# Attention and post-norm kernel: stack loads on two queues, the first batch in another order, and a two-instruction layer norm at a batch's end

### What does this kernel compute?

```python
q, k, v = (_heads(hs @ W.T + b) for W, b in ((Wq, bq), (Wk, bk), (Wv, bv)))
scores = einsum('bhqd,bhkd->bhqk', q, k) * SCALE
eq, ek = _heads(hs @ Weq.T + beq), _heads(hs @ Wek.T + bek)
decay = exp(-DECAY * abs(pos[:, None] - pos[None, :]))
esc = einsum('bhqd,bhkd->bhqk', eq, ek) * SCALE * decay
attn = softmax(scores + ENT * esc)
sup = einsum('bhsd,hod->bhso', v, mix_w) + mix_b
mixed = v + SUP * a * cos(p) * sup + SUP * a * sin(p) * roll(sup, 1)   # a, p from sigmoid and tanh of hs
ctx = einsum('bhqk,bhkd->bhqd', attn, mixed)
res = hs + ctx @ Wo.T + bo
y = (res - mean(res)) * rsqrt(var(res) + EPS) * ln_g + ln_b
x = layernorm(hs + y)          # as the reference computes it, with hs the layer's input
x_q = (x.astype(bf16) / s_in).astype(float8_e4m3fn)
k_q = (kernel / s_k).astype(float8_e4m3fn)
out = layernorm(x + ((x_q @ k_q) * (s_in * s_k)).astype(bf16) + bias)
```

### What does the change do?

The change has four pieces. Stack loads are split over the queues of SP (rows of kind 0, the plain keys) and ACT (rows of kind 1). `parts` becomes two buffers, one for each side. The first batch is reordered: the first stack is loaded whole, the second half's stores wait for it, `place_maxima(0, 0)` comes right after the stores of parts 2 and 3, and the late constants move from SP to ACT, apart from `hs`. At a batch's end, the first layer norm's normalisation, scale and shift are two DVE instructions a tile in place of one on DVE and two whole-batch instructions on POOL; and the quantisation has 7 steps in place of 9.

```diff
-        parts = sb("parts", [P, 3, 2, S], bf16)
+        parts_all = sb("parts", [P, 2, 3, 2, S], bf16)
+        parts = [parts_all[:, i, :, :, :] for i in range(2)]
...
+        def load_rows(eng, kind, b, g):
+            for side, stack in ((1, Kst), (0, Qst)):
+                eng.dma_start(stack[kind * 64:kind * 64 + ROWS, g, :, :, :]..., stacked[b, side, g, kind]...)
+        def load_plain(eng, b, g):
+            load_rows(eng, 0, b, g)
+            eng.dma_start(Kp[0:ROWS, g % 2, :, :], stacked[b, 1, g, 0, :, :, :, 0, :]...)
...
@@ SP, first batch
-            take(in_rest, hsT_sb[:, S:B * S], hsT[:, S:B * S])      # third of the rest
+            take(in_rest, hsT_sb[:, S:B * S], hsT[:, S:B * S])      # last of the rest
...
-            load_rows(sp, Qst, 0, 0, 0, FIRST, first_in)
-            load_rows(sp, Qst, 0, 0, 0, SECOND, stacks_in[0])
+            sp.wait_ge(const_set, 7)
+            load_plain(sp, 0, 0)
             sp.wait_ge(early_split, 6)
+            sp.wait_ge(stacks_in[0], 16 * FIRST_LOADS)
             for k in range(2):
                 for part in range(MP):
                     store_part(sp, parts_early[k], 0, k, part, (1,), early_stored[1])
...
             load_stacks(0, 1)
             store_parts(0, 2)
             store_parts(0, 3)
-            load_stacks(0, 2)
-            sp.wait_ge(v_mixed, 5)
-            take_late()
...
                     place_maxima(b, c)
-                    if not (first and c == 0) and not (last and c >= 2):
+                    if not (last and c >= 2):
                         load_stacks(b, c + 2)
+                    if first and c == 0:
+                        sp.wait_ge(v_mixed, 5)
+                        for h_ in range(2):
+                            take(in_late, hs_sb[:, h_ * 8:h_ * 8 + 8, :], ...)
@@ ACT
             def cast_hi(b, k):
                 hold(act, faced_ready, piece(b, k))
-                hold(act, parts_stored, 16 * STORES * (4 * b + (k - 2)))
-                nc.scalar.activation(parts[:, 0, :, :], faced[:, :, :], ACT.Copy)
+                hold(act, parts_stored[k % 2], 16 * STORES * (2 * b + (k // 2 - 1)))
+                nc.scalar.activation(parts[k % 2][:, 0, :, :], faced[:, :, :], ACT.Copy)
...
+            load_rows(nc.scalar, 1, 0, 1)
+            for dst, src in (kern, s_in, s_k, wo, bo, ln_g, ln_b, fbias):
+                nc.scalar.dma_start(dst, src).then_inc(in_late, 16)
+            def load_tangled(b, c):
+                bb, g = (b, c) if c < NG else (b + 1, c - NG)
+                hold_apart(act, st_ready, 64 * b + 16 * (c - 3))
+                for side in range(2):
+                    hold_apart(act, parts_stored[side], stored(bb, g))
+                load_rows(nc.scalar, 1, bb, g)
...
                                 exps(b, c - (k < 0), k % 16 // 4, k % 4)
+                            if (t, j) == (0, 1) and not (last and c >= 2):
+                                load_tangled(b, c + 2)
@@ POOL
-                if slot == 9:
-                    nc.gpsimd.tensor_tensor(x1[:, :, :], x1[:, :, :], rows(g_sb), ALU.mult)
-                    nc.gpsimd.tensor_tensor(x1[:, :, :], x1[:, :, :], hs_b[:, :, :], ALU.add)
...
-            for step in range(3):
-                split(0, 2, step)
-            split(0, 3, 0)
+            for k in (2, 3):
+                for step in range(3):
+                    split(0, k, step)
...
-            split(0, 3, 1)
-            split(0, 3, 2)
@@ DVE
-                        ins = v.tensor_tensor(t1, a, a, ALU.mult)
-                        ins = v.tensor_scalar(t1, t1, 448.0 ** 2, 3e38, ALU.is_gt, ALU.mult)
-                        ins = v.tensor_scalar(t1, t1, 3e38, 0.0, ALU.mult, ALU.mult)
+                        ins = v.tensor_scalar(t1, a, OVER, 0.0, ALU.mult, ALU.mult)
...
-                if here == (8, 2):
-                    normalize(x1, x1, 9, 4)
+                if here == (7, 4):
+                    for t in range(NT):   # (x - mean) * ln_g
+                        step(v.scalar_tensor_tensor(out=x1[:, t, :], in0=x1[:, t, :], scalar=mv[:, t, 0:1],
+                                                    in1=g_sb[:, :], op0=ALU.subtract, op1=ALU.mult), False)
+                if here == (9, 0):
+                    for t in range(NT):   # * rstd + (hs + ln_b)
+                        step(v.scalar_tensor_tensor(out=x1[:, t, :], in0=x1[:, t, :], scalar=rstd[:, t:t + 1],
+                                                    in1=hs_b[:, t, :], op0=ALU.mult, op1=ALU.add), False)
...
-                            if (t, j) == (0, 0):
+                            if (t, j) == (0, 3):
                                 copy_maxima(b, c)
```

More of the change, by code:

```diff
@@ L25 @@
 NEG = -3.0e38
+OVER = 1.125 * 2.0 ** 119
 ONE_TWICE = 1.0 + 0x3F80 / 2.0 ** 23
@@ L175, in attention_block @@
         ones_set = sem("ones_set")
-        first_in = sem("first_in")
         early_ready = sem("early_ready")
@@ L188, in attention_block @@
         parts_ready = sem("parts_ready")
-        parts_stored = sem("parts_stored")
+        parts_stored = [sem("parts_stored0"), sem("parts_stored1")]
         stacks_in = [sem(f"stacks_in{i}") for i in range(NG)]
@@ L222, in attention_block @@
         MAXIMA_AT = (0, 2)
-        PE_C, DVE_C, POOL_C, ACT_C = 4, 47, 10, 5
+        PE_C, DVE_C, POOL_C, ACT_C = 4, 49, 8, 5
         NORMED_AT, OUTPUT_AT, QUANTIZED_AT, FFN_AT = (3, 2), (6, 1), (13, 3), (14, 1)
@@ L259, in attention_block @@
         LOADS, FIRST_LOADS, STORES = 6, 5, 12
-        FIRST, SECOND, ALL = slice(0, 2), slice(2, 4), slice(0, 4)
         def store_part(eng, what, b, k, part, halves, s):
@@ L271, in store_part, with stored @@
                         .then_inc(s, 16)
[L273 to L283, removed]
+        def load_rows(eng, kind, b, g):
+            for side, stack in ((1, Kst), (0, Qst)):
+                eng.dma_start(stack[kind * 64:kind * 64 + ROWS, g, :, :, :].rearrange("p j f n -> p (j f n)"),
+                              stacked[b, side, g, kind].rearrange("t d j f n -> (t d) (j f n)")).then_inc(stacks_in[g], 16)
+        def load_plain(eng, b, g):
+            load_rows(eng, 0, b, g)
+            eng.dma_start(Kp[0:ROWS, g % 2, :, :],
+                          stacked[b, 1, g, 0, :, :, :, 0, :].rearrange("t d j n -> (t d) j n")).then_inc(stacks_in[g], 16)
+        def stored(bb, g):
+            return 16 * STORES * (2 * bb + g // 2)
         def clear_maxima(eng, g):
@@ L317, in _ @@
             take(in_rest, id_sb[:, :], ident)
[L319 to L329, removed]
+            take(in_rest, hsT_sb[:, S:B * S], hsT[:, S:B * S])
             def store_parts(b, k):
@@ L334, in store_parts @@
                     hold_apart(sp, ready, piece(b, k))
-                    store_part(sp, parts, b, k, part, (0, 1), parts_stored)
+                    store_part(sp, parts[k % 2], b, k, part, (0, 1), parts_stored[k % 2])
             def load_stacks(b, c):
@@ L341, in load_stacks @@
                 hold_apart(sp, s_ready, 64 * b + 16 * (c - 1))
-                if isinstance(bb, int) and bb == 0 and g < 2:
+                if isinstance(bb, int) and (bb, g) == (0, 1):
                     sp.wait_ge(early_stored[1], 16 * STORES)
                 else:
[L345 to L348, removed]
+                    for side in range(2):
+                        hold_apart(sp, parts_stored[side], stored(bb, g))
+                load_plain(sp, bb, g)
                 clear_maxima(sp, g)
@@ L395, in body @@
                     place_maxima(b, c)
-                    if not (first and c == 0) and not (last and c >= 2):
+                    if not (last and c >= 2):
                         load_stacks(b, c + 2)
+                    if first and c == 0:
+                        sp.wait_ge(v_mixed, 5)
+                        for h_ in range(2):
+                            take(in_late, hs_sb[:, h_ * 8:h_ * 8 + 8, :],
+                                 hs.rearrange("(i p) d -> p i d", p=P)[:, h_ * 8:h_ * 8 + 8, :])
                     if not last:
@@ L424, in entangled @@
                 if isinstance(b, int) and (b, c, t) == (0, 0, 0):
-                    pe.wait_ge(first_in, 16 * 5)
                     pe.wait_ge(stacks_in[0], 16 * FIRST_LOADS)
@@ L523, in ending @@
                 if (slot, i) == QUANTIZED_AT:
-                    after_dve(33)
+                    after_dve(35)
                     for t in range(NT):
@@ L631, in cast_hi @@
                 hold(act, faced_ready, piece(b, k))
-                hold(act, parts_stored, 16 * STORES * (4 * b + (k - 2)))
-                nc.scalar.activation(parts[:, 0, :, :], faced[:, :, :], ACT.Copy).then_inc(hi_ready, 1)
+                hold(act, parts_stored[k % 2], 16 * STORES * (2 * b + (k // 2 - 1)))
+                nc.scalar.activation(parts[k % 2][:, 0, :, :], faced[:, :, :], ACT.Copy).then_inc(hi_ready, 1)
             def cast_mid(b, k):
                 hold(act, left_ready, piece(b, k))
```

(92 more changed lines are left out.)

### Where does the old version spend its time?

How to read it: one execution, slowest core, us unless ns; L and a number is a source line. 1 busy time by engine, 2 the same in 40 slices (tenths; PEclk the granted TensorE clock), 3 DMA queues, 4 the chain that set the end, 5 groups by cost and what they waited for, 6 DMA issues and landing times. The chain is left out here.

```text
span 453.6 us, 8915 instructions
## 1 busy us (share of the span) xinstructions
PE 320.7 (71%) x2564; PEld 189.7 (42%) x2564; DVE 326.8 (72%) x916; ACT 207.8 (46%) x349; POOL 168.4 (37%) x140
## 2 busy tenths in 40 slices
PE   3536650598989798887685989887569897979301
PEld 1334420354555455554252556444335554534200
DVE  4629990389968677789867777897878787985353
ACT  1440020366657374656362567555343554568111
POOL 9461085164643472455223434481132001203121
PEclk9758965599999899999977899998696999999655
DMA  7989779569688596868643769694755563000000
GB/s 175 213 202 210 193 178 166 138 145 204 134 199 145 160 188 176 220 118 202 127 106 95 132 170 174 172 204 98 117 135 98 87 107 56 4 4 0 25 0 23
DMA packets 32560, 60.10 MB, mean 132 GB/s; under 512 B 7695, under 2 KB 16271, under 8 KB 29583
## 3 DMA queue, kind: packets, MB, share of 16 engines
q1 hardware_dynamic: 31432, 57.73, 58.7%
q10 hardware_dynamic: 1088, 1.90, 1.9%
HBM read 32.54 MB, written 26.21 MB: 130 GB/s over the span
## 5 line engine op out<-in xcount | busy, mean ns | idle before, releaser
L1011 DVE CUSTOM_DVE_ANT_0 R_sb<-SB,fixed 128x512 f32<-128x512 f32 x256 | 168.8, 688 | 64.2 <-PE SB L450 26.9
L643 ACT ACTIVATE PT<-ST 128x512 f32<-128x512 f32 x248 | 143.5, 598 | 148.2 <-PE ST L474 109.0
L468 PE MATMUL ST<-id_sb,R_sb 128*128 128x128 f32 x248 | 74.4, 300 | 19.0 <-DMA Qst<-mrows 18.2
L445 PE MATMUL SB<-Kp,Qst 128*128 128x128 bf16 x256 | 60.0, 234 | 35.9 <-DVE mx L1011 34.2
L485 PE MATMUL CB<-PT,Vst 128*32 128x512 f32 x512 | 70.5, 624 | 0.2 <-ACT PT L643 0.2
L450 PE MATMUL SB<-Kst,Qst 128*128 128x384 bf16 (+2 forms) x192 | 57.0, 298 | 0.0
L469 PE MATMUL ST<-Qst,ones 128*128 128x128 bf16 x248 | 56.6, 228 | 0.0
L770 POOL TENSOR_TENSOR faced<-faced,parts 128x1024 f32<-128x1024 f32 x14 | 30.0, 2139 | 66.6 <-ACT parts L633 66.5
L447 PE MATMUL SB<-Kst,Qst 128*128 128x128 bf16 (+2 forms) x192 | 54.6, 285 | 0.0
L471 PE MATMUL ST<-Qst,Kst 128*128 128x384 bf16 (+2 forms) x186 | 53.7, 289 | 0.0
L474 PE MATMUL ST<-Qst,Kst 128*128 128x128 bf16 (+2 forms) x186 | 52.9, 284 | 0.0
(11 more groups left out here) (150 smaller groups left out, 483.1 us busy)
## 6 DMA issues: line engine op xcount, KB each, us to landing
Kst<-stacked SPq DMA_DIRECT2D x30, 384.0 KB
Qst<-stacked SPq DMA_DIRECT2D x30, 384.0 KB
stacked<-parts SPq DMA_DIRECT2D x56, 192.0 KB, 5.3
stacked<-parts SPq DMA_DIRECT2D x56, 128.0 KB, 2.3
stacked<-parts SPq DMA_DIRECT2D x56, 64.0 KB, 1.7
Kp<-stacked SPq DMA_DIRECT2D x15, 192.0 KB
stacked<-R_sb SPq DMA_DIRECT2D x8, 192.0 KB, 5.6
hs_sb<-in_hs SPq DMA_DIRECT2D x2, 512.0 KB, 8.5
```

Of the source, the lines that this page charges most:

```text
L445: s = mm(bank[:, 0:P], Qst[:, g, j, 0, tile], Kp[:, g % 2, j, tile], start=True, stop=True)
L468: mm(bank[:, tile], scored(g % 2, GH * t + j, P), id_sb[:, :], start=True, stop=False, is_transpose=True)
L643: nc.scalar.activation(PT[:, t % 2, j, :], turned_bank(b, c, 4 * t + j)[:, :], ACT.Exp).then_inc(exp_ready, 1)
L1011: v.tensor_tensor_reduce(out=scored(g % 2, i), in0=score_bank(i)[:, :], in1=fixed(j), scale=1.0, scalar=NEG, op0=ALU.add, op1=ALU.max, acc ...
```

### How fast was the old version?

| quantity | before |
|---|---|
| time, median of 3 runs | 458.62 us (453.08 to 459.12) |
| profiled execution: time / span | 455.54 us / 453.6 us |
| mean granted TensorE clock, share of full speed | 0.87 |
| busy: PE / DVE / ACT / POOL | 71% / 72% / 46% / 37% |
| DMA moved, mean rate | 60.10 MB, 132 GB/s |
| queue of SP (q1) / of ACT (q10), share of 16 engines | 58.7% / 1.9% |

### Faster or slower?

The edit saved 3.5% of the run time.

| quantity | before | after |
|---|---|---|
| time, median | 458.83 us (453.08 to 459.12, 4 runs) | 440.67 us (437.40 to 443.65, 4 runs) |
| ratio to before, 95% interval | 1 | 0.9646 [0.9587, 0.9705] |
| profiled execution: time / span | 455.54 / 453.6 us | 438.43 / 436.5 us |
| busy: PE / DVE / ACT / POOL | 71 / 72 / 46 / 37% | 75 / 75 / 47 / 36% |
| queue of SP / of ACT, share of 16 engines | 58.7 / 1.9% | 49.0 / 17.0% |

A forecast was written before the change was run, and what follows sets the result against it. The prediction took the first batch's long wait for the maxima and the last batch's serial ending to bound the kernel. It summed 458.6 - 13 - 3.7 + 2 = 443.9, about 444 us, range 433 to 455.

The forecast's parts named there:

- the late stores: First batch: 24 part stores begin at 40.94 us, late because ACT's cast waits 21.7 us for the single parts buffer.
- 13 us of an 18.5 us wait: First batch: the first transposed scores' weight load waits 18.5 us for the maxima; 13 us of that counted as gained.
- fuller DMA engines: First batch: DMA engines, already busy, must move nearly the same bytes in less time; a loss without its own size.
- the first stack's load would hold the next stores back: First batch: the first stack's load now delays the next stores; a loss without its own size.
- The ending, 3.7 us: Last batch's end: two POOL instructions leave the chain, 2.6 us, and the quantisation drops two instructions, about 1.1 us.
- ACT's wait for stores, a cost of 2 us: ACT, issuing two loads a group, waits for part stores to land: 0.3 us in each of some 7 groups.
- The rival in which it costs 14 us: ACT's store wait costs 2 us in each of 7 groups, first batch gains only 8: about 461 us; no own chance.
- the copy of the maxima three tiles later: First batch: the maxima are copied three tiles later; listed as a loss without its own size.

### Why was the prediction right, and where it was wrong?

The forecast was 444 us against 458.6, and the kernel took 440.67 us, 3.5% less. The main cause was the one named: in the first batch the write of the row maxima, which the first transposed scores need, stood in SP's line behind 24 stores, a stack load and the late constants. Moving that load and the constants behind the maxima, and giving the parts a second buffer, alone took 446.5 us where the kernel before took 455.0, ratio 0.9816. That is half of the measured gain. The maxima went out at 60.0 us in place of 80.4. The order did most of it: with the load and the constants moved and one buffer kept, they went out at 63.2 us and the kernel took 449.4 us. The forecast laid the late stores on the single buffer; with the buffers alone the maxima still went out only at 72.6 us.

**The first batch, 13 us of an 18.5 us wait.** The mechanism held. The size was somewhat too high: after the change the lead is 17.3 us at the first transposed scores, 11.4 us at the copy of the first group's contexts and 8.1 us at the second's. The forecast named the reason for the loss, fuller DMA engines, and the traces bear it out for the most part. From the first transposed scores to the second group's contexts the DMA engines were at 0.92 of their time in place of 0.71, and TensorE waited 7.3 us for DMAs that came late. The granted clock was lower there too, 0.86 against 0.94, but with the copy of the maxima put back to the first tile the same stretch ran at 0.97 and still took 49 us, where it took 43 before the change and 52 after. So a loss of 6 us comes without any loss of clock. That the full DMA engines cause it is read from the waits; no run took enough traffic away to show it.

**The first stack whole, and the later stores of the first batch.** The forecast said the first stack's load would hold the next stores back. It does: they are issued from 33.45 us on in place of 25.49 us. In return the first scores start no sooner: at 33.5 to 35.7 us in the five traces of kernels with this piece, at 34.0 to 35.6 us in the five without it. No run undid this piece alone. The kernel that changed only order and buffers sends the first maxima at 60.0 us and copies its first contexts at 92.9 us, the full change at 62.3 and 96.5 us.

**The ending, 3.7 us.** It was right. Behind the copy of the last contexts the changed kernel is 4.3 us shorter, and over all traces the new ending is 4.0 us shorter than the old. With the new ending alone the kernel was 3.6 us faster by the ratio, 0.9921, but only 1.1 us by the medians, so how much of it reaches the time is less sure.

**ACT's wait for stores, a cost of 2 us, and nothing said for the second queue.** The wait was put somewhat low: the profile puts 2.3 us down to it, and with three gaps right behind ACT's loads it comes to 7.9 us in 7 groups, about 1.1 us in each, where the forecast allowed 0.3 us. What of that reached the time no run shows. The rival in which it costs 14 us did not come about. The step that failed is that only this cost was counted. The forecast gave the second queue no gain, and listed the copy of the maxima three tiles later among the losses. With all loads put back on SP's queue the changed kernel took 469.4 us, 28 us more. TensorE's matmuls then waited 41.5 us for stacks in place of 2.3. With the copy put back to the first tile and both queues kept it took 447.7 us, 9.7 us more by the ratios. TensorE's matmuls then waited 40.0 us for DVE in place of 30.1. So the later copy is a gain where the loads don't stand behind it; with one queue it brought none (469.4 against 459.8 us, or 4.4 us more by the ratios, which is not clear of their intervals). With both pieces undone the changed kernel loses 24 us by the ratios, less than the 28 and 9.7 us of the two undone one by one.

**The sum.** The ratios of the first-batch piece (0.9816) and the ending (0.9921) multiply to 0.974, and the full change has 0.9646. About 1%, 4 us, is left for the second queue with the later copy, net of what the other rewrites cost. That remainder is as large as the uncertainty of the three ratios together, which from their intervals I estimate at 1%. The cost of the other rewrites isn't small: with one queue and the early copy, the kernel with all of them took 459.8 us, where 0.974 of 455 would be 443. A part of it lies in the first batch, whose first contexts were copied at 102.5 us there against 92.9 us with order and buffers alone, and TensorE's matmuls waited 25.3 us for stacks against 17.8. What the rest is was not tried. That the forecast came within 3.3 us is thus also owed to misjudged terms of opposite sign: a first batch put too high, and, put at nothing, a gain of the second queue and a cost of the other rewrites, each above 10 us by these numbers, that nearly cancel.

The queue's worth can be set beside the Trainium skill, "DMA: Bandwidth & Descriptors", section "Issuing engines are not separate DMA queues": DMAs started by several engines run on the same 16 DMA engines, and starting them on several saves only the sequencer's time. This case doesn't bear out "only", if it is read as a small thing. ACT's two loads take 0.8 us to issue (0.32 and 0.45), and one queue in place of two cost 12 us with the early copy and 28 us with the late one. The traces suggest another reason for a part of it: SP's loads stand in program order behind the write of the maxima, and ACT's don't. At one group ACT's went out at 103.86 us and SP's at 106.73 us. The same page of the Trainium skill, section "Queues, rings and completion order", says that each DMA engine takes turns between the queues it has work for. By that rule ACT's loads would also not stand behind the stores in SP's queue. No run here separates this from the earlier issue.

### What carries over to other kernels?

Read an in-order queue as a list of what stands ahead of the one small transfer that the compute engines wait for, and count both its program order and what the entries ahead wait for: here the order alone brought the write from 80.4 to 63.2 us, the second buffer alone to 72.6 us, and both to 60.0 us. When a load moves to a second queue, look at which waits it no longer stands behind; that may let another instruction, here the copy of the maxima, move to where its own engine wants it. Price coupled pieces together, and by their place in the whole: undone one by one the two cost 28 and 9.7 us, undone together 24 us, and beyond the order, the buffers and the ending the whole change gained only about 4 us.

### What did the runs show of the hardware that was not expected?

The issue of a small DMA can hold its engine for long. The load of `wo`, 64 KB, took SP 7.25 us to issue right behind the stack loads and 1 MB of hs in the kernel with two buffers alone, and 4.79 us in the kernel before. In the changed kernel ACT issued the same load, with neither right ahead of it, in 0.45 us:

```profile
46.16 0.45 ACTq L707 DMA_DIRECT2D wo_sb<-in_wo  x1
```

So a constant that nobody needs yet held back the maxima by its issue alone. Where it stood behind them, in the kernel with the order alone, it still took 4.21 us of SP's line. Stores show the same: twelve of them took SP 15.25 us to issue from 70.24 us on, behind the stack load and hs, and the next twelve 9.67 us. No run shows whether it is the amount queued ahead or the load on the DMA engines that sets this time.
